# Two attentions in one kernel: a merged stage ahead of each score loop, and the joining of the heads moved into it

**Profiler page.** One profiled execution on the slowest core, in us unless ns is written; L12 is line 12 of the kernel. 1 busy time (PEld: TensorE's weight loads), 2 busy tenths in 40 slices (PEclk: granted clock), 3 DMA queues, 4 the chain that ended last, 5 costly groups with the idle time before them and its releaser, 6 DMA issues.

```text
span 4057.4 us, 53344 instructions; the slowest of 8 cores (4009.8 to 4057.4 us)
## 1 busy us (share of the span) xinstructions
PE 3189.0 (79%) x13963; PEld 1269.2 (31%) x14240; DVE 2249.8 (55%) x3000; ACT 1937.8 (48%) x3292; POOL 515.7 (13%) x402
## 2 busy tenths in 40 slices
PE   2547778777568889998457888888886588989998
PEld 1212222222224434443222222222222233434443
DVE  4355555554256846442558777677770556664542
ACT  2267776767433524321102767677787034342321
POOL 0021577778100000000000000000000000000000
PEclk9778888887679999999688989899998799999898
DMA  6574354334534444445400000000000634454534
GB/s 163 110 242 141 103 133 128 128 124 142 179 129 144 161 156 156 151 161 172 135 6 6 6 1 6 6 6 1 1 1 21 208 135 138 154 168 149 175 132 161
DMA packets 122953, 450.15 MB, mean 111 GB/s; under 512 B 15312, under 2 KB 15568, under 8 KB 122192
## 3 DMA queue, kind: packets, MB, share of 16 engines
q1 hardware_dynamic: 85360, 306.20, 22.3%
q0 software_dynamic: 37312, 140.53, 12.2%
HBM read 402.50 MB, written 61.87 MB: 114 GB/s over the span
## 4 chain that ended last, share of the span: by engine, by line
PE 56%; DVE 12%; issue 10%; DMA 9%; ACT 8%; POOL 4%; SPq 1%; DVEq 0%; ACTq 0%; POOLq 0%
PE PA L405 9%; PE PA L425 7%; PE PA L555 7%; PE PB L555 7%; PE PA L594 6%; PE PB L594 5%; PE PB L382 5%; PE PA L357 5%; ACT E L770 4%; POOL wtr L1282 3%; DVE mx L967 2%; PE PB L330 2%; PE PB L503 1%; DMA betaT<-beta 1%; ACT sil L836 1%
## 5 line engine op out<-in xcount | busy, mean ns | idle before, releaser
L967 DVE TENSOR_REDUCE mx<-PB 128x2 f32<-128x1024 f32 (+2 forms) x832 | 946.9, 1161 | 452.6 <-PE PB L382 325.9
L770 ACT ACTIVATE E<-PA 128x512 bf16<-128x512 f32 (+3 forms) x1664 | 909.2, 570 | 417.0 <-PE PA L405 291.7
L425 PE MATMUL PA<-E,Vp 128*128 128x512 bf16 (+3 forms) x1583 | 645.4, 408 | 74.5 <-DVE QB L950 39.4
L555 PE MATMUL PA<-xT,WGU 128*128 128x512 bf16 x2005 | 465.6, 391 | 41.7 <-DVE tgb L1207 32.8
L555 PE MATMUL PB<-xT,WGU 128*128 128x512 bf16 x2006 | 464.9, 392 | 23.3 <-DVE tgb L1207 10.8
L405 PE MATMUL PA<-QA,KA 65*128 65x512 bf16 (+1 forms) x832 | 353.4, 426 | 124.1 <-ACT E L770 118.1
L357 PE MATMUL PA<-actT,WQK 128*128 128x512 bf16 x999 | 336.7, 402 | 88.8 <-DVE QB L943 57.5
L405 PE MATMUL PA<-QB,KB 128*128 128x512 bf16 (+3 forms) x809 | 316.7, 393 | 97.4 <-ACT E L770 95.2
L382 PE MATMUL PB<-KA,QA 64*128 64x512 bf16 (+2 forms) x832 | 342.3, 411 | 42.2 <-DVE mx L967 31.2
L1282 POOL TENSOR_SCALAR wtr<-w 128x1024 bf16<-128x1024 int16 x96 | 347.9, 3624 | 100.0 <-ACT w L737 98.8
L382 PE MATMUL PB<-KB,QB 64*128 64x512 bf16 (+2 forms) x832 | 343.9, 413 | 0.0
(11 more groups left out here) (139 smaller groups left out, 3004.2 us busy)
## 6 DMA issues: line engine op xcount, KB each, us to landing
WGU<-wgu_t SPq DMA_DIRECT2D x256, 512.0 KB, 3.6
WD<-wd_t SPq DMA_DIRECT2D x128, 512.0 KB, 3.6
win<-wg POOLq DMA_DIRECT2D x64, 512.0 KB, 5.1
win<-wu POOLq DMA_DIRECT2D x64, 512.0 KB, 4.5
win<-wd POOLq DMA_DIRECT2D x64, 512.0 KB, 4.1
X<-x SPq DMA_DIRECT2D x8, 2048.0 KB, 24.3
wgu_t<-wtr POOLq DMA_DIRECT2D x64, 256.0 KB, 3.0
X<-x2scr SPq DMA_DIRECT2D x8, 2048.0 KB, 32.5
```

The costliest lines, as they stand in the source:

```text
L425: pe.matmul(OB[group % 2][:, c0:512], Vc[:, kt, c, 64 * hl:64 * hl + 128], E[t % 4][:, c0:512], start=(kt == 0), stop=last, skip_group_che ...
L555: mm = pe.matmul(GU[G % 2][:, b * 512:(b + 1) * 512], WGU[K % 3][:, u * D + ic * 128:u * D + (ic + 1) * 128], xT[G % 2][:, ic * 512:(ic + ...
L770: act.activation(E[t % 4][:, c0:512], SB[t % 2][:, c0:512], AF.Exp, scale=0.125).then_inc(S["exp"], 1)
L967: dve.tensor_reduce(mx4[:, qt, :, ch], ps[:, :, 0:w], AXX, ALU.max).then_inc(S["aread"], 1)
```

**Starting point.**

| what | before |
|---|---|
| median of 3 runs (lowest to highest) | 4051.29 us (4045.63 to 4124.59) |
| profiled execution: its own time | 4058.9 us |
| span of the slowest core in the profile | 4057.4 us |
| busy: TensorE, VectorE, ScalarE, GpSimd | 3189.0, 2249.8, 1937.8, 515.7 us |
| ahead of the first loop (read from 20 us stretches) | 0 to about 300 us |
| first loop; adding the heads up to the feed-forward | to about 1065; to about 1112 us |
| ahead of the second loop | about 1935 to 2195 us |
| second loop; projection and store | to about 3132; to about 3220 us |

**Computes.**

```python
x = x + attn_a(layernorm(x) * gamma + beta)   # 16 heads of 64, causal
x = x + ffn(layernorm(x))
x = x + attn_b(layernorm(x))                  # 16 heads of 64, no mask
x = x + ffn(layernorm(x))

def attn(xn):                                 # causal: the upper triangle masked
    q, k, v = heads(xn @ w_qkv.T)
    o = softmax(q * 64 ** -0.5 @ k.T) @ v
    return merge(o)                           # attn_b: merge(o) @ w_proj.T + b_proj

def weight_quant(w):                          # all three FFN weights, 1024 x 4096
    scale = 1.0 / clip(mean(abs(w)), 1e-5)
    return clip(round(w * scale), -1, 1) / scale
```

**Modification.** Each attention becomes one stage without a barrier up to its end. Transposes go through the score banks, first projections through the O banks, values through half of PB; half of the values (16 of 32 half tiles) come with pair 0's maxima. ScalarE evicts the values, VectorE did so before. Pads are set after the last normalisation, those of groups 1 and 2 inside the loop. The last pair runs by query block (both heads of a block in turn), and as soon as a block is normalised its four token tiles are added or projected within the next block's tiles; the last four come after the loop. Of the quantisation, GpSimd now multiplies and rounds and VectorE clamps (`bounded`), each fourth tile from tile 168; before it was each fifth from tile 112. The staged copy of the first attention's Q/K weights is gone; GpSimd's queue loads them.

```diff
+def last_tiles(causal):
+    return [(hl, qb, kt) for qb in range(4) for hl in range(2)
+            for kt in range(4 * qb + 4 if causal else NTT)]
+def ring(tt):
+    return 8 + tt % 4 if tt // 4 % 2 == 0 else tt % 4
+def end_due(causal):
+    tiles = last_tiles(causal)
+    first = [i for i, (_, _, kt) in enumerate(tiles) if kt == 0] + [len(tiles)]
+    each = 8 if causal else 16
...
+    for qb in range(3):
+        i0, i1 = first[2 * qb + 2] + 5, first[2 * qb + 4] - 1
...
 TensorE, ahead of the loop
+                turn(0)
+                turn(1)
+                project_first(0)
+                for v in range(8):
+                    values(v)
+                turn(2)
+                project_first(1)
+                for v in range(8, 16):
+                    values(v)
+                turn(3)
+                project_first(2)
+                project_first(3)
+                v, m, ns = 16, 0, len(slots)
+                pe.wait_ge(S["wqk1"], n.up("wqk1", 16))
+                for i in range(ns):
+                    while v < 16 + v_upto(i, ns):
+                        values(v)
+                        v += 1
+                    while m < p_upto(i, ns):
...
+                        project_qk(1, k, ic, k % 2)
...
+                    maxima(0, i)
 TensorE, in the loop and behind it
+                    if c + 1 == NPAIR:
+                        for (tt, m0, m1) in edue[i]:
+                            join(tt, m0, m1)
...
+                for tt in range(12, NTT):
+                    join(tt, 0, 8 if causal else 16)
 ScalarE, ahead of the loop and in it
+                for v in range(8):
+                    take_values(v)
+                    if causal:
+                        magnitudes(1)
...
+                    while v < 16 + v_upto(i, ns):
+                        take_values(v)
+                        v += 1
                         if causal:
-                            magnitudes(9 if c else 2)
+                            magnitudes(2)
...
-                    if causal and t < 96 and t % 3 == 0:
+                    if causal and t < 144 and t % 3 == 0:
                         magnitudes(1)
...
-                    if causal and t >= 112 and t % 5 == 2 and (t - 112) // 5 < 96:
-                        rounded((t - 112) // 5)
 VectorE
+                def bounded(w):
+                    dve.wait_ge(S["q_mul"], w + 1)
+                    if w >= 2:
+                        dve.wait_ge(S["q_out%d" % (w % 2)], 16 * (w // 2))
+                    dve.tensor_scalar(wtr[w % 2][:, :], w16[w % 2][:, :], -1.0, 1.0,
+                                      ALU.max, ALU.min).then_inc(S["q_pos"], 1)
...
+                    if t < 32 and t % 4 == 2:
+                        pad(1 + t // 16, t // 4 % 4)
...
+                    if causal and t >= 168 and t % 4 == 0 and (t - 168) // 4 < 96:
+                        bounded((t - 168) // 4)
 GpSimd
             def integers():
+                pool.wait_ge(S["q_rcp"], 1)
                 for i in range(96):
+                    if i in (0, 10, 24, 38):
+                        weight_qk(True, 4 + (0, 10, 24, 38).index(i))
                     if i + 2 < 96:
                         fetch(96 + i + 2)
-                    pool.wait_ge(S["q_mul"], i + 1)
-                    pool.tensor_scalar(q[:, :], w16[:, :], -1.0, 1.0, ALU.max, ALU.min).then_inc(S["q_pos"], 1)
...
+                    if i >= 2:
+                        pool.wait_ge(S["q_pos"], i - 1)
+                    pool.tensor_scalar(w16[i % 2][:, :], win[i % 3][:, :], thr[:, 4 + m:5 + m], None,
+                                       ALU.mult).then_inc(S["q_mul"], 1)
+                    if i:
+                        store(i - 1)
+                store(95)
 every engine
-            ln_v(0)
-            barrier(pe, n)
             attn(True)
             barrier(pe, n)
-            add_heads()
-            barrier(pe, n)
             ffn(0)
             barrier(pe, n)
-            ln_v(1)
-            barrier(pe, n)
             attn(False)
             barrier(pe, n)
-            project()
-            barrier(pe, n)
             ffn(1)
```

More of the change, by code:

```diff
@@ L67, in b_tiles @@
             for kt in range(4 * qb + 4 if causal else NTT)]
+def last_tiles(causal):
[7 more added lines that the diff above has]
+    each = 8 if causal else 16
+    due = [[] for _ in tiles]
+    for qb in range(3):
+        i0, i1 = first[2 * qb + 2] + 5, first[2 * qb + 4] - 1
+        for i in range(i0, i1):
+            u, end = 4 * each * (i - i0) // (i1 - i0), 4 * each * (i - i0 + 1) // (i1 - i0)
+            while u < end:
+                tt, m = divmod(u, each)
+                k = min(each - m, end - u)
+                due[i].append((4 * qb + tt, m, m + k))
+                u += k
+    return due
 def a_slots(causal):
@@ L253, in build_nc @@
     qtot = sb("qtot", [128, 3], F32)
+    mx = sb("mx", [128, NTT * 2 * 4], F32)
+    negm = sb("negm", [128, 4 * 8], BF16)
+    mT = [sb("mT%d" % i, [8, 128], BF16) for i in range(4)]
     assert cur[0] <= offs["xnf"] + 4 * D
@@ L301, in tensor_prog, with taken, attn @@
             n = Tally()
-            def ln_v(f):
+            def taken(b):
+                pe.wait_ge(S["qkA" if b % 2 == 0 else "qkD"], 2 * (b // 2 + 1))
+            def attn(causal):
+                tiles, slots = b_tiles(causal), a_slots(causal)
+                ends, edue = last_tiles(causal), end_due(causal)
+                adue, (pdue, _) = a_due(causal), p_due(causal)
+                nb, nt = len(tiles), NPAIR * len(tiles)
+                exp0, pv0, norm0 = n.now("exp"), n.now("pv"), n.now("norm")
+                burst0 = n.now("burst")
+                f = 0 if causal else 1
+                rep = NPAIR * f
                 def turn(g):
@@ L316, in turn @@
                         mm.then_inc(S["ltr"], 1)
[L318 to L341, removed]
-            def taken(b):
-                pe.wait_ge(S["qkA" if b % 2 == 0 else "qkD"], 2 * (b // 2 + 1))
-            def attn(causal):
-                tiles, slots = b_tiles(causal), a_slots(causal)
-                adue, (pdue, _) = a_due(causal), p_due(causal)
-                nb, nt = len(tiles), NPAIR * len(tiles)
-                exp0, pv0, norm0 = n.now("exp"), n.now("pv"), n.now("norm")
-                burst0 = n.now("burst")
-                rep = 0 if causal else NPAIR
+                def values(v):
+                    tt, nn = divmod(v, 2)
+                    if v % 8 == 0:
+                        pe.wait_ge(S["lcp"], 32 * f + 8 * (v // 8) + 8)
+                    if v == 0:
+                        pe.wait_ge(S["wv"], 16 * (f + 1))
+                    if 32 * f + v >= 2:
+                        pe.wait_ge(S["vcp"], 32 * f + v - 1)
+                    for ic in range(NIC):
+                        mm = pe.matmul(VB[nn], actT[:, ic * T + tt * 128:ic * T + (tt + 1) * 128],
+                                       WV[:, ic * D + nn * 512:ic * D + (nn + 1) * 512],
+                                       start=(ic == 0), stop=(ic == NIC - 1))
+                    mm.then_inc(S["vmm"], 1)
@@ L395, in score @@
                     c, i = divmod(t, nb)
-                    hl, qb, kt = tiles[i]
+                    hl, qb, kt = (tiles if c + 1 < NPAIR else ends)[i]
                     c0 = first_col(qb, kt)
+                    if i == 0 and c < 3:
+                        pe.wait_ge(S["pads"], 12 * f + 4 * (c + 1))
+                    if t == 0:
+                        pe.wait_ge(S["aread"], n.now("slot"))
                     if kt == 0:
@@ L427, in value, with project_first @@
                               skip_group_check=True).then_inc(S["pv"], 1)
-                pe.wait_ge(S["pads"], 12 * (1 if causal else 2))
-                for c in range(2):
-                    if c == 0:
+                def project_first(qn):
+                    if qn == 0:
                         pe.wait_ge(S["wqk0"], n.up("wqk0", 16))
[L435 to L454, removed]
@@ new lines, in project_first, with join @@
+                    pe.wait_ge(S["lcp"], 32 * f + 8 * qn + 8)
+                    for k in (qn, 4 + qn):
+                        if n.now("burst") >= 2:
+                            taken(n.now("burst") - 2)
+                        for ic in range(NIC):
+                            project_qk(0, k, ic, k // 4)
+                        n.up("burst")
+                def join(tt, m0, m1):
+                    ps = (tt % 2) * 1024
+                    if m0 == 0:
+                        if tt == 0:
+                            pe.wait_ge(S["aread"], n.now("slot"))
+                            if not causal:
+                                pe.wait_ge(S["wprj"], 16)
+                        if tt >= 2:
+                            pe.wait_ge(S["otA" if causal else "prX"], tt - 1)
+                        if tt % 4 == 0:
+                            pe.wait_ge(S["norm"], norm0 + 8 * NPAIR - 6 + tt // 2)
+                    for m in range(m0, m1):
```

(142 more changed lines are left out.)

323 lines of the change are left out of this document (112 added, 211 removed).

**Predicted.** Taking waits in serial stages outside the two score loops as what the change removes, it summed 4051 - 85 - 60 - 28 - 50 - 10 = 3818 us, and said 3825 us for contention, between 3760 and 3915 us.

**After the run.** Run time went down by 6.1%.

The changed kernel took 3822.53 us (median of 4 runs, 3797.95 to 4048.24) against 4048.46 us before: a ratio of 0.9392 with a 95% interval of 0.9358 to 0.9425, so it is faster by 6.1%. The ratio leaves out executions in which the cores of one die ran at a lower granted clock than the others, the median does not; the two executions that it keeps took 3798 and 3801 us. The profiled execution took 3800.74 us.

The account below looks back on a forecast made before the run.

Parts of the forecast that it names:

- Starts forecast at 215 and 200 us: Stages before the two score loops: overlapping values, first projections, pads and maxima brings minus 85 and minus 60 us.
- 60 us of loading X: Both starts: the load of X, some 60 us, stays after the change.
- 60 us of TensorE work: Both starts: 60 us of TensorE work stays after the change.
- Maxima stage of 95 us in the second start, with VectorE's 64 reductions as its floor: Starts: a maxima stage of 70 us in the first attention and 95 us in the second stays, floored by VectorE.
- First loop forecast at 10 us less: First score loop: GpSimd needs about 4.7 us a weight, four tiles give 4.9 us, so it gains about 10 us.
- the strongest way to the other side: First loop: GpSimd's multiplication takes 7 us, loop grows some 310 us, time 4130 us; slower by over 2%: 0.03.
- First end forecast at 28 us less: After the first loop: 12 of 16 token tiles move into the last pair; end falls from about 47 to 18 us.
- Second end forecast at 50 us less after 18 us given back in the loop: After the second loop: end falls from about 88 to 20 us; 192 matmuls in the loop return some 18 us.

**Why the prediction was right, and where its terms were not.**

The prediction gave 3825 us, within 3760 to 3915 us; the kernel took 3822.53 us in the median, 0.9392 of the time before (0.9358 to 0.9425). That the two agree within 3 us is luck: the forecast's terms add up to 3818 us, and the two executions that the ratio rests on took 3798 and 3801 us. The main cause of the gain is that serial stages around the two score loops went away: the starts fell from 296.1 to 210.7 us and from 255.4 to 202.6 us, the ends from 57.1 to 15.9 us and from 90.1 to 27.0 us, 242.5 us in all. It is mostly waiting that went: in the first start TensorE's idle time fell from 163 to 82 us, its busy time from 132 to 128 us. A second cause is the first loop, which lost 39.7 us; the second loop gave back 40.4 us.

- **Starts forecast at 215 and 200 us: right in size, but not from the forecast's terms.** They measured 210.7 and 202.6 us. The terms named for them, 60 us of loading X, 60 us of TensorE work and a maxima stage (pair 0's row maxima) of 70 and 95 us, add up to 190 and 215 us and not to 215 and 200. Measured, up to the first eviction (first start) or the first transposes (second start), from there to the first maxima, and from there to the loop, the three are 56, 83 and 72 us in the first start and 36, 68 and 99 us in the second. The maxima stage was right; the work between was too small in the first start, and the load too large in the second. What the starts gained is made of several parts, each shown by undoing it alone. Sixteen weight magnitudes moved out of the first start are worth 35 us there, 2.2 us each: the 512 KB transfers come at that pace, while ScalarE itself takes 1.24 us for one. Running half of the values under pair 0's maxima is worth 24 us in the first start and 9 us in the second. Setting only pair 0's pads ahead of the loop and projecting pair 0 early is worth 12 and 20 us, though TensorE's wait for the pads had been 28.6 and 28.9 us in one piece. Normalising the second token group before the statistics of the third is worth 0 and 16 us: in the second start of the kernel before, those statistics waited 11.49 us for their load of X. That adds up to 71 of 85 us and 45 of 53 us; the effects need not add, and the removed barrier, the removed staged copy of the Q/K weights and the eviction of the values by ScalarE in place of VectorE were not tried alone.
- **Maxima stage of 95 us in the second start, with VectorE's 64 reductions as its floor: right in size, above the floor.** It took 99 us; 64 reductions of 1.22 us are 78 us. With all values moved ahead of it VectorE is busy 19.55 of 20 us; with half of them among the maxima it is 15 to 18, and waits 17.8 us in the stage for TensorE's scores in place of 2.1 us, since TensorE takes each group of values ahead of the next scores. That is why overlapping 128 matmuls saved 9 us and not their 28.
- **First loop forecast at 10 us less, because GpSimd at 4.7 us a weight would hold a cadence of 4.9 us: this step failed.** It lost 40 us. With the rounding alone put back on ScalarE the loop took 774.9 us (before 768.7, changed 729.0). ScalarE's passes of 1144 ns delayed the exponentials: TensorE's wait for them in 400 to 860 us was 58.9 us before, 35.5 us after, and 59.1 us with the rounding back. Over the whole loop, putting the rounding back added 23 us of TensorE's idle time and 26 us to its busy time: the same matmuls took 614 us in place of 588 us, at a mean granted clock of 0.83 in place of 0.85. So a pass that makes TensorE wait costs it twice here; that the waits are what lowered the clock was not tested by itself. The prediction had the row of ScalarE's pass and the row of the exponential in hand, but priced the engine that would take the work over and not the one that was relieved. GpSimd's pass, taken as 3624 ns, measured 2849 ns, so that a weight takes about 4.0 us of its time (2.85 and two issues of 0.54 and 0.64) and the cadence does not bind. That also disposes of the strongest way to the other side, a multiplication of 7 us.
- **First end forecast at 28 us less: it lost 41 us.** The forecast put it at 47 us before and 18 after; it measured 57.1 and 15.9 us. Most of the difference is the length before, which was read too short from 20 us stretches. The joined transposes and additions cost the first loop nothing: its last pair took 63.4 us with them and 62.6 us without.
- **Second end forecast at 50 us less after 18 us given back in the loop: right in mechanism, too good in size.** The end lost 63 us and the last pair grew by 22 us (95.5 us again with all tiles projected after the loop). The prediction's give-back of 18 us was close. What it missed is that moving eight pads of 1765 ns into the second loop's first 32 tiles lengthens that pair from 128.7 to 139.0 us (134.8 to 139.1 us over six executions with these pads in the loop); with all pads ahead it took 126.2 us. The rest of the second loop's 40 us is 8 us, as wide as the 976 to 984 us over which executions of the same loop scattered.

The errors cancelled in part: first loop and first end came out 43 us better than forecast, second loop and second end 27 us worse, and the starts 7 us worse.

The Trainium skill (GPSIMD Engine Reference, section 4.1, Engine selection) calls one-input elementwise work on GpSimd roughly line-rate. This trace does not agree for the pass that was moved, which also converts f32 to int16: the same multiplication and rounding of 1024 elements a partition took 2849 ns on GpSimd and 1141 ns on ScalarE. Moving it still paid, since GpSimd had idle time and ScalarE had the exponentials to feed.

**What to carry to other kernels.**

When a pass moves from one engine to another, price what the relieved engine feeds as well as what the new one can hold: 96 passes of 1144 ns on an engine that is only some 70% busy cost the loop 46 us when they were put back, half of it in TensorE's waits for the next exponential and half in matmuls that took longer at a lower granted clock. Stages that run one behind the other around a loop are worth merging, but take each piece's gain from the engine that paces the stage: 16 transfers were worth 35 us, 128 matmuls between 9 and 24 us. Work put into a loop with idle time is free only while the loop's pacing engine has room: 96 transposes cost the causal loop nothing, 192 matmuls cost the other one 22 us, and eight short memsets on VectorE 6 to 13 us.

**What the runs showed of the hardware that was not expected.**

The magnitudes of the first start come at 2.2 us each whether 32 or 48 of them are in its last part, with 212 to 239 GB/s moved on one core while all eight run, where another stretch of the kernel before moved 364 GB/s. ScalarE's own time for one is 1.24 us. Each transfer took 4.7 us from issue to landing with three buffers in turn, so that the round trip of the buffers gives the same 2.2 us (an estimate: that time, 1.24 us of ScalarE and 0.53 us of issue, divided by three); which of the two sets the pace was not tested. Memsets of one row and of 64 rows of 2048 bf16 elements both take 1765 ns. The Trainium skill (VectorE: DVE Perf Modes, section Zero memsets can be issued as uint32) says that a memset takes one cycle an element whatever the type, so that zeros in bf16 can be written as half as many uint32. That a memset's time here goes by the elements of a partition (6.88 us for 8192) and not by rows agrees with the first half; other types were not set, and the shorter form, which fits the pads of zeros, was not run.
